# Four transformer layers in one Trainium2 kernel: new engine orders and PSUM banks, key copies and split parts shared otherwise, set-up loads reordered

## Chip, cores and metric

The kernel runs on one core of a Trainium2 chip. The metric is the device time of one execution in microseconds, lower is better. Engines are named as in the profile: PE (TensorE matmul), PEld (TensorE weight load), DVE (VectorE), ACT (ScalarE), POOL (GpSimd), SP (the queue of SyncE, which here only issues DMAs).

## What is computed

`x` has shape (16, 128, 144): 16 batches of 128 tokens with 144 channels. Four conditioned transformer layers follow one another, each with its own weights:

```
ada = silu(c) @ W_ada + b_ada            # (16, 6*144): shift, scale, gate, twice
h = norm(x) * (1 + scale) + shift
q, k, v = split(h @ W_qkv + b_qkv)       # 16 heads of 9 channels
q, k = head_norm(q), head_norm(k)        # layers 1 and 3 only
o = softmax(q k^T / 3) v
x = x + gate * (o @ W_proj + b_proj)
h = norm(x) * (1 + scale2) + shift2
x = x + gate2 * (gelu(h @ W1 + b1) @ W2 + b2)     # 576 hidden
```

Layers 0, 2 and 3 use a layer norm, layer 1 an RMS norm. Layers 1 and 3 also normalise each head's query and key ("normed" below). All is kept near float32 accuracy.

## The kernel before

**Work.** Everything lives in SBUF and PSUM. A batch is one tile of 128 tokens; layers have 16 batches, so there are 64 batch passes `b` (NB) and 32 pair passes `p` (NP), since the MLP works on two batches at once. Each engine runs `for t in range(NP + 7)`, a software pipeline: step `t` handles two batches in attention and one pair in the MLP, each stage some steps behind the one before. The order of the calls inside a step is written out by hand, one list for each engine. Engines meet only through semaphores.

**Attention of one batch b.** DVE makes `hs` (`modulate1`, `modulate2`), POOL splits its last 16 channels into bf16 parts (`split1` to `split4`). PE transposes (`hT`, L625, L626), ACT copies out, and PE computes queries, keys and values (`qkv_mm`, L643, L644). For the scores, queries and keys are each written as three bf16 parts: ACT's `first_part` (L920) writes the rounded part into `stack`, DVE takes the `remainder` (L1196), ACT's `second_part` (L925) rounds that, and POOL's `third_part` (L1567) what is left, once for queries and once for keys. Six slots of 10 columns for each head hold the parts in the combinations that the product needs; DVE fills the repeated slots with two copies (`first_slots`, 640 elements for each row, and `second_slots`, 320, both L1271). PE transposes the stack (`tq` L656, `tk` L670); DVE copies the queries out (`query_stack` L1288); the keys are copied by DVE in layers 0 and 2 (`key_stack` L1295) and by ACT in layers 1 and 3 (L932). PE computes scores in two halves (`query_scores` L686, 60 rows), DVE takes each group's row maximum (`maxima` L1303, four for each batch), POOL splits the maxima (`max1` to `max4`), PE transposes them (`mT_tr` L696), ACT copies (L938), and SP moves these rows into the query stack by DMA (`maxima_rows` L331). Then PE computes the transposed scores minus the maximum (`key_scores` L709, 63 rows), ACT takes the exponential (`exps` L946, four for each batch), and PE multiplies by the values (`values` L726, tiles of 128 rows by 32 columns, each of four heads in its own column group). After that `copy_oT` (ACT), `ob` (PE L739), `sums` and `divided` (DVE, writes `o`, L1318, L1324), `oT_tr` (L750, L751), `copy_otA`/`copy_otB` (ACT), `proj` (L762, L763), `gate` (DVE L1334) and `add1` (POOL).

**Kinds of matmul.** `query_scores` and `key_scores` use the array as two tiles of 64 rows, `values` as four tiles of 32 columns; all other matmuls use the whole array.

**MLP of a pair.** `stats2`, `moments2`, `variance2`, `root2`, `modulate2_1`, `modulate2_2`, `split2_1` to `split2_4`, `h2T` (L778, L780), `fc1` (L795, L796, five chunks), `gelu` (ACT L998, with a table load before and after), `fc2` (L809, in four pieces), `gate2`, `add2`.

**Head norm.** DVE computes 1/sqrt on 64 columns for two batches in 12 small steps (`guard`, `halve_exponent`, `guess`, then three rounds of the three-step `newton`, L1240, L1243, L1245), interleaved with other work, then `normalised` (L1260) twice.

**Banks.** All eight PSUM banks are shared. The constants `HT_BANK` ... `F_BANK` say which bank each product of an even or odd batch uses. Before PE writes a bank, an `..._after` function waits until the bank's last reader is done; for example `qkv_mm` of an odd batch writes bank 0 after `ob_read(b - 5)`, which is `divided` of that batch. These functions are derived from the order and the banks.

**Set-up.** SP issues the loads of the conditioning weights (`load_ada`, 128 rows and 17 rows of 3456 bytes for each layer), of the first weights and so on; ACT issues all four loads of `x`. PE runs `FIRST_FILL` dummy matmuls, then for layers 0 and 1 (q = 0) and again for 2 and 3 (q = 1) the conditioning products, each followed by `ADA_FILL` dummies of 512 columns. ACT (`gates`) and DVE (`conditioning`) finish them into `m_sb`; SP stores them to `mod_scratch` in HBM and loads them back, broadcast over the partitions (`load_mod`, 442 KB each, for a pair and a half layer). DVE does `first_statistics` of all 16 batches before its loop. `split_weights` and `centre_weights` are DVE work on the next layer's weights, put at the end of steps 2 to 5, 11 to 14, 17 to 22 and of step 23.

Of the kernel before, what the change touches and what calls it, by code (L numbers as in the profile page):

```python
# [22 lines left out]
L = 4  # L23
# [5 lines left out]
KB = CR + 1  # L29
KS = 6 * CR + 3  # L30
# [24 lines left out]
Q_STEPS = 12  # L55
FIRST_FILL, ADA_FILL = 12, 2
# [3 lines left out]
HT_BANK = 3, 5  # L60
QKV_BANK = 1, 0
TQ_BANK = 4, 7
TK_BANK = 3, 2
MT_BANK = 7, 1
AV_BANK = 6, 5
OB_BANK = 0, 6
OT_BANK = 4, 4
PJ_BANK = 3, 4
S_BANK = (2, 3, 4, 6), (5, 3, 2, 5)
K_BANK = (7, 6, 7, 5), (5, 3, 2, 7)  # L70
T2_BANK, W_BANK = 6, 2
F_BANK = 4, 6, 7
KT_DVE = ()


def build(nc, x_in, cT, wcat, wlast, masks, wproj, w2cat, aff, qkaff, ident, out):
    scratch = nc.dram_tensor("mod_scratch", (B, L, ACOLS), F32, kind="Internal").ap()
    ctx = ExitStack()
    with ctx:
# [6 lines left out]
        def sems(*names):  # L86
# [67 lines left out]
        ada_b = mod1[0:KB, B // 2:B, :].rearrange("p b c -> p (b c)").rearrange("p (l c) -> p l c", l=L)  # L154
# [5 lines left out]
        s_b = sb("s_b", [KB, 2 * B])  # L160
# [25 lines left out]
        x1_rdy, rem_rdy, x2_rdy, x3q_rdy, x3k_rdy, slots1, slots2, tq_pe, tk_pe, qT_sb, kT_dve, kT_act = sems(  # L186
            "x1_rdy", "rem_rdy", "x2_rdy", "x3q_rdy", "x3k_rdy", "slots1", "slots2", "tq_pe", "tk_pe", "qT_sb",
# [93 lines left out]
        def _(sp):  # L281
# [7 lines left out]
            load_w(sp, 0)  # L289
            load_ada(sp, 2)  # L290
            load_ada(sp, 3)
            def next_ws(l):

                sp.wait_ge(ws_step, 3 * l - 1)
                load_ws(sp, l)

            def keep_mod(l):

                for half in range(2):
                    row = 2 * B * (2 * (l % 2) + half)  # L300
                    sp.dma_start(scratch[:, l, half * 3 * C:(half + 1) * 3 * C], m_sb[row:row + B, l // 2, :]
                                 ).then_inc(mod_out[l > 0], 16)

            for q in range(2):
                sp.wait_ge(ada_mod, 2 * (q + 1))
                sp.wait_ge(ada_gate, 2 * (q + 1))
                keep_mod(2 * q)
                keep_mod(2 * q + 1)
                if q == 0:
                    sp.wait_ge(mod_out[0], 32)  # L310
                    for half in range(2):
                        for j in range(PAIRS // 2):
                            load_mod(sp, 0, half, j)
            sp.dma_start(qk_g[:], qkaff[:, 0, :].partition_broadcast(P)).then_inc(ld_qk, 16)
            sp.dma_start(qk_b[:], qkaff[1, 1, :].partition_broadcast(P)).then_inc(ld_qk, 16)
            sp.wait_ge(ada_mm, 2)
            for half in range(2):
                for j in range(PAIRS // 2, PAIRS):
                    load_mod(sp, 0, half, j)
            load_w(sp, 1)  # L320
            next_ws(1)
            sp.wait_ge(mod_out[1], 32 * (L - 1))

# [47 lines left out]
        def _(pe):  # L371
# [1440 lines left out]
```

## Time and profile before

| | us |
|---|---|
| median of 3 runs (684.89 to 686.67) | 684.94 |
| the profiled execution's own time | 685.45 |
| its span | 683.7 |
| PE busy | 602.2 |
| DVE busy | 545.8 |
| ACT busy | 483.1 |
| POOL busy | 392.9 |

The span is the time from the first to the last instruction of the profiled execution; its own time has 1.8 us more around it. Busy shares are averages over stages with different limits. The profile's rows name a line of the kernel, the engine, the operation and output<-input.

### The profile page before, as it was taken

The numbers are of one execution on the slowest core, as the hardware profiler recorded it, in microseconds if no ns is written. First come the engines' busy times: TensorE is split into PE (matmuls) and PEld (weight loads), VectorE is DVE, ScalarE is ACT, GpSimd is POOL, SyncE is SP. The second block draws the span as 40 slices with busy tenths as digits, with TensorE's granted clock in tenths as the row PEclk, the third lists the DMA queues.
The fourth block names the chain that finished last, engine by engine and source line by source line (L and its number), as shares of the span: only waits on it lengthen the run. The fifth ranks groups of instructions, "written<-read, shape, count | busy, mean of one in ns | idle before, by whom it ended". The sixth has DMA issues, their size and how long they took to land.

```text
span 683.7 us, 22141 instructions
## 1 busy us (share of the span) xinstructions
PE 602.2 (88%) x7312; PEld 428.9 (63%) x7312; DVE 545.8 (80%) x1639; ACT 483.1 (71%) x1159; POOL 392.9 (57%) x1100
## 2 busy tenths in 40 slices
PE   4357779999999989989999999999999999999976
PEld 1034557676666667766777666676666666776655
DVE  1566787787989899999888888787999999999622
ACT  0024556777788888888876776767788889888744
POOL 3043344445666666666666544445777888885522
PEclk7567999999999999999999999999999999999989
DMA  9391000111111111221112112201111101000000
GB/s 272 119 391 54 2 30 20 37 55 56 55 56 55 56 56 35 84 80 55 56 56 55 55 55 79 76 23 52 57 56 54 57 29 29 4 12 3 12 28 27
DMA packets 29325, 41.75 MB, mean 61 GB/s; under 512 B 5454, under 2 KB 27086, under 8 KB 29214
## 3 DMA queue, kind: packets, MB, share of 16 engines
q1 hardware_dynamic: 26958, 39.09, 18.0%
q10 hardware_dynamic: 2256, 1.25, 0.7%
q8 instruction: 62, 1.02, 0.6%
q14 instruction: 49, 0.40, 0.2%
HBM read 38.14 MB, written 1.40 MB: 58 GB/s over the span
## 4 chain that ended last, share of the span: by engine, by line
PE 64%; DVE 15%; issue 8%; DMA 4%; ACT 4%; POOL 3%; SPq 2%; DVEq 0%; ACTq 0%; POOLq 0%
PE bank L809 11%; PE bank L726 9%; PE bank L795 8%; PE bank L643 5%; PE bank L656 4%; PE bank L709 4%; PE bank L686 4%; DMA mod<-in_wcat 2%; PE bank L670 2%; PE bank L762 2%; DVE mx L1303 2%; PE bank L796 2%; PE bank L763 2%; DMA qkT<-mT 2%; ACT e L946 2%
## 5 line engine op out<-in xcount | busy, mean ns | idle before, releaser
L1303 DVE TENSOR_REDUCE mx<-bank 128x4 f32<-128x512 f32 x256 | 166.3, 680 | 21.9 <-PE bank L686 21.4
L946 ACT ACTIVATE e<-bank 128x512 f32<-128x512 f32 x256 | 138.6, 601 | 31.6 <-PE bank L709 30.1
L809 PE MATMUL bank<-w,gT 128*128 128x144 f32 (+1 forms) x640 | 106.1, 298 | 0.0
L726 PE MATMUL bank<-e,v 128*32 128x128 f32 x2048 | 84.7, 285 | 14.7 <-ACT e L946 14.7
L795 PE MATMUL bank<-h2A,wa 128*128 128x256 f32 x320 | 93.1, 387 | 1.6 <-ACT h2A L972 1.6
L809 PEld LDWEIGHTS bank<-w,gT 128*128 128x128 f32 (+1 forms) x640 | 85.4, 190 | 6.3
L1567 POOL TENSOR_TENSOR stack<-rem,stack 128x144 bf16<-128x144 f32 x128 | 57.9, 473 | 52.2 <-ACT stack L925 52.0
L643 PE MATMUL bank<-wa,hA 128*128 128x432 f32 x128 | 62.1, 568 | 11.6 <-DVE o L1324 10.9
L726 PEld LDWEIGHTS bank<-e,v 128*32 128x32 f32 x2048 | 50.1, 111 | 32.4 <-issue 21.6
L1582 POOL TENSOR_TENSOR m<-mx,zeros 128x16 bf16<-128x16 f32 x64 | 17.1, 267 | 89.7 <-DVE mx L1303 89.7
L998 ACT ACTIVATE gT<-bank 128x512 f32<-128x512 f32 (+1 forms) x96 | 48.6, 523 | 18.1 <-PE bank L796 16.9
L686 PEld LDWEIGHTS bank<-qkT 60*128 60x128 bf16 x1024 | 31.1, 94 | 47.6 <-issue 45.8
L686 PE MATMUL bank<-qkT 60*128 60x128 bf16 x1024 | 51.0, 217 | 8.8 <-DVE mx L1303 4.3
L795 PEld LDWEIGHTS bank<-h2A,wa 128*128 128x128 f32 x320 | 49.5, 193 | 14.1 <-ACT h2A L972 1.8
L709 PE MATMUL bank<-qkT 63*128 63x128 bf16 x1024 | 51.4, 221 | 6.9 <-DMA qkT<-mT 6.7
L1271 DVE COPY stack<-stack 128x640 bf16<-128x640 bf16 (+1 forms) x128 | 44.9, 353 | 14.3 <-ACT stack L925 13.9
L1288 DVE COPY qkT<-bank 128x1024 bf16<-128x1024 bf16 x64 | 44.0, 688 | 14.6 <-PE bank L656 13.0
L709 PEld LDWEIGHTS bank<-qkT 63*128 63x128 bf16 x1024 | 30.5, 95 | 34.0 <-DMA qkT<-mT 23.1
L796 PE MATMUL bank<-h2B,ws 99*128 99x256 bf16 x160 | 43.9, 274 | 0.0
L656 PE MATMUL bank<-idb,stack 128*128 128x128 bf16 x512 | 40.0, 221 | 2.1 <-POOL stack L1567 1.0
L982 ACT ACT_TABLE_LOAD x32 | 41.1, 1283 | 0.6
L986 ACT ACT_TABLE_LOAD x31 | 39.8, 1283 | 0.5
(146 smaller groups left out, 1481.2 us busy)
## 6 DMA issues: line engine op xcount, KB each, us to landing
mod<-mod_scratch SPq DMA_DIRECT2D x64, 432.0 KB, 4.6
wa<-in_wcat SPq DMA_DIRECT2D x4, 576.0 KB, 7.1
qkT<-mT SPq DMA_DIRECT2D x128, 6.0 KB
mod<-in_wcat SPq DMA_DIRECT2D x4, 432.0 KB
ws_raw<-in_wlast SPq DMA_DIRECT2D x4, 414.6 KB
w<-in_w2cat SPq DMA_DIRECT2D x4, 360.0 KB, 9.3
x<-in_x ACTq DMA_DIRECT2D x4, 288.0 KB, 12.6
out_x<-x SPq DMA_DIRECT2D x8, 144.0 KB, 1.9
```

Source lines behind the costliest of these rows:

```text
L643: pe.matmul(dst, hA[:, par, :], wa[:, w, QKV:QKV + 3 * C], start=True, stop=False)
L656: tr = pe.transpose(bank_b[TQ_BANK[par]][:, i * P:(i + 1) * P], stack[:, par, 2 * i:2 * i + 2, :], idb[:])
L686: mm = pe.matmul(bank[S_BANK[par][2 * h + half]][:, a * T:(a + 1) * T], qT[r, u, i, :], kT[r, u, i, :], start=True, stop=True)
L709: mm = pe.matmul(bank[K_BANK[par][2 * h + half]][:, a * T:(a + 1) * T], kT[r, u, i, :], qT[r, u, i, :], start=True, stop=True)
L726: mm = pe.matmul(bank[AV_BANK[par]][VW * a:VW * (a + 1), h * T:(h + 1) * T], v_flat[:, at_head:at_head + VW], e[:, par, g * GRP + a, :], s ...
L795: pe.matmul(dst, wa[:, w, cols], h2A[:, par, :], start=True, stop=False)
L796: pe.matmul(dst, ws[:, w, cols], h2B[:, par, :], start=False, stop=True).then_inc(fc1_pe[c], 1)
L809: mm = pe.matmul(bank[W_BANK][:, u * C:(u + 1) * C], gT[0:k, par, c, u * T:(u + 1) * T], w2[0:k, w, c, :], start=(c == 0), stop=(c == FC - 1))
L946: act.activation(e[:, par, g * GRP:(g + 1) * GRP, :], bank[K_BANK[par][g]][:], ACT.Exp, scale=float(D) ** -0.5).then_inc(e_rdy[g], 1)
L998: act.activation(gT[0:m, p % 2, cs, :], bank[F_BANK[k]][0:m, 0:width], ACT.Gelu_apprx_tanh if p < 2 * PAIRS else ACT.Gelu).then_inc(gelu_r ...
L1303: dve.tensor_reduce(mx[:, par, g * GRP:(g + 1) * GRP], bank[S_BANK[par][g]][:].rearrange("p (h k) -> p h k", k=T), AX_X, ALU.max).then_inc ...
L1567: pool.tensor_tensor(slots[:, of, k, 0:D], heads(rem[:, par, :])[:, of, :], slots[:, of, 3, 0:D], ALU.subtract).then_inc((x3q_rdy, x3k_rdy ...
```

## The change

Nothing is computed at another precision of storage and all stages stay. What changes:

- **Orders.** The lists of calls of a step are new on all four compute engines. On PE the 64-row and 32-column matmuls stand together more often. `proj` of an odd batch moves from the middle of its step to the start of the next one.
- **Banks.** New bank constants, and with them new `..._after` waits: `qkv_mm` of an even batch now follows `av_read(b - 4)`, of an odd batch `pj_read(b - 6)` (the `gate` of that batch).
- **Split parts.** `second_slots` on DVE is gone. The key slots are renumbered so that the repeated slots are neighbours, and ACT's `second_part` writes both of its slots at once, 576 elements for each row where it wrote 288. `first_slots` still copies 640.
- **Key copies.** `KT_DVE = (0,)`: in layers 1 and 3 DVE copies the keys of even batches, ACT those of odd ones.
- **Head norm.** 10 steps in place of 12: one round of `newton` and one four-step round of higher order (`halley`).
- **Set-up.** The 17-row loads become 32-row ones. SP loads the conditioning weights of all layers before the first weights, and the last three quarters of `x` after them. ACT stores layer 0's conditioning, waits for the stores, and loads the first four pairs back; SP issues the other first loads inside its loop. `ADA_FILL` is 10 in place of 2. Of `first_statistics` three quarters move to the ends of steps 0 to 2.

```
-Q_STEPS = 12
-FIRST_FILL, ADA_FILL = 12, 2
+Q_STEPS = 10
+CUBE = (3 / 8) ** 0.5
+FIRST_FILL, ADA_FILL = 12, 10
-HT_BANK = 3, 5            TQ_BANK = 4, 7     TK_BANK = 3, 2     MT_BANK = 7, 1
-AV_BANK = 6, 5            OB_BANK = 0, 6     OT_BANK = 4, 4     PJ_BANK = 3, 4
-S_BANK = (2, 3, 4, 6), (5, 3, 2, 5)          K_BANK = (7, 6, 7, 5), (5, 3, 2, 7)
-T2_BANK, W_BANK = 6, 2    F_BANK = 4, 6, 7   KT_DVE = ()
+HT_BANK = 6, 3            TQ_BANK = 7, 3     TK_BANK = 6, 4     MT_BANK = 6, 7
+AV_BANK = 1, 6            OB_BANK = 4, 7     OT_BANK = 5, 5     PJ_BANK = 6, 0
+S_BANK = (3, 7, 4, 6), (5, 7, 3, 4)          K_BANK = (3, 6, 7, 4), (5, 3, 2, 7)
+T2_BANK, W_BANK = 4, 2    F_BANK = 2, 5, 2   KT_DVE = (0,)
 def load_ada(eng, l):
-    eng.dma_start(ada_b[:, l, :], wcat[l, P:P + KB, ADA:])...     # KB = 17
+    eng.dma_start(ada_b[:, l, :], wcat[l, P:P + KA, ADA:])...     # KA = 32
 # SP, set-up
-    load_ws(sp, 0); load_w(sp, 0); load_ada(sp, 2); load_ada(sp, 3)
+    load_ws(sp, 0); load_ada(sp, 2); load_ada(sp, 3); load_w(sp, 0); load_x(sp, 1..3)
 # ACT, set-up
+    gates(0)
+    act.wait_ge(ada_gate, 1); act.wait_ge(ada_mod, 2)
+    keep_mod(act, 0)
+    act.wait_ge(mod_out[0], 32)
+    for j in range(PAIRS // 2):
+        load_mod(act, 0, 0, j)
+    gates(1)
 # tq and tk
-    pe.wait_ge(slots2, b + 1)
+    pe.wait_ge(x2_rdy, b + 1)
 # ACT second_part
-    act.copy(stack[:, b % 2, :, 3 * SW:3 * SW + D], heads(rem[:, b % 2, :])).then_inc(x2_rdy, 1)
+    dst = bass.AP(stack, at, [[4 * H * HW, P], [H * HW - SW, 2], [HW, H], [SW, 2], [1, D]])
+    src = bass.AP(rem, b % 2 * 2 * C, [[4 * C, P], [C, 2], [D, H], [0, 2], [1, D]])
+    act.copy(dst, src).then_inc(x2_rdy, 1)
 # PE, one step: order before
-key_scores(2t-5,1) query_scores(2t-4,1) key_scores(2t-5,0) qkv_mm(2t-1) query_scores(2t-4,0)
-oT_tr(2t-6) values(2t-5,0) h2T(t-5) values(2t-5,1) tq(2t-3) tk(2t-3) ob(2t-5) proj(2t-6)
-fc1(t-5,0) query_scores(2t-3,1) mT_tr(2t-4) fc1(t-5,1..4) query_scores(2t-3,0) oT_tr(2t-5)
-fc2(t-5,0,(0,1,2)) key_scores(2t-4,0) fc2(t-5,0,(3,4)) hT(2t) proj(2t-5) key_scores(2t-4,1)
-fc2(t-5,1,(0,1,2)) values(2t-4,0) mT_tr(2t-3) fc2(t-5,1,(3,4)) hT(2t+1) values(2t-4,1)
-tq(2t-2) tk(2t-2) ob(2t-4) qkv_mm(2t)
 # and now
+proj(2t-7) key_scores(2t-5,0) query_scores(2t-4,1) key_scores(2t-5,1) qkv_mm(2t-1)
+values(2t-5,0) query_scores(2t-4,0) oT_tr(2t-6) h2T(t-5) values(2t-5,1) tq(2t-3) fc1(t-5,0)
+ob(2t-5) fc1(t-5,1..2) mT_tr(2t-4) tk(2t-3) fc1(t-5,3..4) proj(2t-6) query_scores(2t-3,1)
+query_scores(2t-3,0) fc2(t-5,0,(0,1,2)) key_scores(2t-4,0) fc2(t-5,0,(3,4)) oT_tr(2t-5)
+fc2(t-5,1,(0,1,2)) hT(2t) key_scores(2t-4,1) values(2t-4,0) hT(2t+1) fc2(t-5,1,(3,4))
+mT_tr(2t-3) values(2t-4,1) tk(2t-2) tq(2t-2) ob(2t-4) qkv_mm(2t)
 # DVE, the start of a step, before and now
-modulate1(2t) sums(2t-6) stats2(2t-7) divided(2t-6) modulate1(2t+1) modulate2(2t)
-maxima(2t-4, 2) maxima(2t-4, 3) second_slots(2t-3) ...
+modulate1(2t) divided(2t-6) query_stack(2t-4) modulate2(2t) gate(2t-7) modulate1(2t+1)
+maxima(2t-4, 3) stats2(2t-8) maxima(2t-4, 2) first_slots(2t-3) ...
 # DVE, the end of a step, before and now
-... remainder(2t-1) first_slots(2t-1) query_stack(2t-2) key_stack(2t-2)
+... remainder(2t-1) key_stack(2t-2) sums(2t-4)
 # ACT, the start of a step, before and now
-key_stack(2t-4) copy_qk(2t-2) exps(2t-5,2) exps(2t-5,1) squares(2t-2) copy_qk(2t-1)
-squares(2t-1) exps(2t-5,0) exps(2t-5,3) ...
+copy_qk(2t-2) squares(2t-2) exps(2t-5,0) exps(2t-5,1) exps(2t-5,3) copy_qk(2t-1)
+exps(2t-5,2) squares(2t-1) ...
```

## Rows read from the trace of the kernel before

**Rows 1.** The page: GB/s that the DMA engines moved, in 40 slices of 17.1 us.
```profile
GB/s 272 119 391 54 2 30 20 37 55 56 55 56 55 56 56 35 84 80 55 56 56 55 55 55 79 76 23 52 57 56 54 57 29 29 4 12 3 12 28 27
```
**Rows 2.** Windows: stretch, its length, busy PE, PEld, DVE, ACT, POOL, clock, DMA.
```profile
360.00:400.00 40.00, 38.52 (x493) 28.32 (x492) 32.20 (x97) 29.14 (x74) 20.79 (x65) 1.00 0.18 48
...
520.00:560.00 40.00, 38.03 (x476) 27.10 (x474) 38.44 (x114) 35.10 (x82) 32.73 (x83) 1.00 0.16 51
```
**Rows 3.** Chain of waits in order of time: start, duration, what.
```profile
340.48 0.74 PE bank L809 x6
...
453.77 0.74 PE bank L809 x6
...
473.00 0.74 PE bank L809 x6
...
607.29 0.77 PE bank L809 x6
```
**Rows 4.** Who waited for whom: us in total, times, longest.
```profile
PE bank L726 <- ACT e L946: 14.7, 17, 1.2
...
PE bank L643 <- DVE o L1324: 10.9, 12, 1.4
```
**Rows 5.** Timeline of PE in one step: start, duration of the run.
```profile
171.47 0.22 PE L626 MATMUL bank<-idb,bs 128*99 128x128 bf16 x1
171.62 0.64 PE L726 MATMUL bank<-e,v 128*32 128x128 f32 x16
...
174.71 0.39 PE L686 MATMUL bank<-qkT 60*128 60x128 bf16 x8
174.93 0.39 PE L709 MATMUL bank<-qkT 63*128 63x128 bf16 x8
...
181.71 0.27 PE L796 MATMUL bank<-h2B,ws 99*128 99x256 bf16 x1
181.91 0.40 PE L686 MATMUL bank<-qkT 60*128 60x128 bf16 x8
182.24 0.23 PE L696 MATMUL bank<-idb,m 128*128 128x128 bf16 x1
...
183.53 0.27 PE L796 MATMUL bank<-h2B,ws 99*128 99x256 bf16 x1
183.64 0.59 PE L795 MATMUL bank<-h2A,wa 128*128 128x256 f32 x2
```
**Rows 6.** Groups of instructions by line and form: busy us, mean ns.
```profile
L925 ACT CAST stack<-rem 128x288 bf16<-128x288 f32 x64 | 33.2, 520 | 4.9 <-DVE rem L1196 4.8
...
L1271 DVE COPY stack<-stack 128x640 bf16<-128x640 bf16 x64 | 23.0, 360 | 0.0
...
L1271 DVE COPY stack<-stack 128x320 bf16<-128x320 bf16 x64 | 22.2, 346 | 14.3 <-ACT stack L925 13.9
L1295 DVE COPY qkT<-bank 128x1024 bf16<-128x1024 bf16 x32 | 21.8, 681 | 0.2 <-PE bank L670 0.2
...
L1243 DVE TENSOR_TENSOR qt<-qt,qrs 128x64 f32<-128x64 f32 x48 | 13.8, 288 | 1.1
```
**Rows 7.** Timeline of the first 40 us, all engines.
```profile
13.90 1.67 PE L385 MATMUL bank<-mod,s_a 128*32 128x432 f32 x8 [8.22 <-DMA mod<-in_wcat]
...
17.10 1.03 PE L375 MATMUL bank<-busy 128*128 128x512 bf16 x2
...
19.05 1.73 SPq L301 DMA_DIRECT2D mod_scratch<-m_sb  x4
...
27.41 1.67 PE L385 MATMUL bank<-mod,s_a 128*32 128x432 f32 x8 [9.28 <-DMA mod<-in_wcat]
...
27.74 4.47 SPq L261 DMA_DIRECT2D mod<-mod_scratch  x8
...
36.77 0.65 DVE L1169 SCALAR_TENSOR_TENSOR hs<-x,mv,mod 128x144 f32<-128x144 f32 x2
```
**Rows 8.** Windows as in rows 2, of set-up.
```profile
24.00:26.00 2.00, 0.00 (x0) 0.00 (x0) 0.73 (x1) 0.00 (x0) 0.00 (x0) 0.50 0.07 28
```

More of the change, by code:

```diff
@@ L29 @@
 KB = CR + 1
+KA = 2 * CR
 KS = 6 * CR + 3
@@ L288, in _ @@
             load_ws(sp, 0)
-            load_w(sp, 0)
             load_ada(sp, 2)
             load_ada(sp, 3)
+            load_w(sp, 0)
+            for q in range(1, 4):
+                load_x(sp, q)
             def next_ws(l):
@@ L295, in next_ws, with first_loads @@
                 load_ws(sp, l)
[L297 to L315, printed above, removed]
-            sp.wait_ge(ada_mm, 2)
[L317 to L322, printed above, removed]
+            sp.wait_ge(ada_mod, 2)
+            sp.wait_ge(ada_gate, 2)
+            keep_mod(sp, 1)
+            sp.wait_ge(ada_mod, 4)
+            sp.wait_ge(ada_gate, 4)
+            for l in range(2, L):
+                keep_mod(sp, l)
+            sp.wait_ge(ada_mm, 2)
+            sp.wait_ge(mod_out[0], 32)
+            def first_loads(t):
+                if t < PAIRS // 2:
+                    load_mod(sp, 0, 0, PAIRS // 2 + t)
+                if t < PAIRS:
+                    load_mod(sp, 0, 1, t)
+                if t == 0:
+                    next_ws(1)
+                elif t == 1:
+                    sp.dma_start(qk_g[:], qkaff[:, 0, :].partition_broadcast(P)).then_inc(ld_qk, 16)
+                    sp.dma_start(qk_b[:], qkaff[1, 1, :].partition_broadcast(P)).then_inc(ld_qk, 16)
+                elif t == 2:
+                    load_w(sp, 1)
+                elif t == 3:
+                    sp.wait_ge(mod_out[1], 32 * (L - 1))
             def maxima_rows(b):
@@ L814, in _ @@
             for t in range(NP + 7):
+                proj(2 * t - 7)
+                key_scores(2 * t - 5, 0)
+                query_scores(2 * t - 4, 1)
                 key_scores(2 * t - 5, 1)
-                query_scores(2 * t - 4, 1)
-                key_scores(2 * t - 5, 0)
                 qkv_mm(2 * t - 1)
+                values(2 * t - 5, 0)
                 query_scores(2 * t - 4, 0)
                 oT_tr(2 * t - 6)
-                values(2 * t - 5, 0)
                 h2T(t - 5)
@@ L866, in _, with gates @@
             act.activation(s_b[0:CR, 0:B], c_b[:], ACT.Silu).then_inc(silu_done, 1)
-            for q in range(1, 4):
-                load_x(q)
-            for q in range(2):
+            def gates(q):
                 act.wait_ge(ada_mm, q + 1)
@@ L1133, in _ @@
             conditioning(1)
-            for q in range(1, 4):
-                first_statistics(q)
             dve.wait_ge(set_stack, 1)
@@ L1426, in _ @@
-                modulate2(2 * t + 1)
+                divided(2 * t - 6)
+                query_stack(2 * t - 4)
+                modulate2(2 * t)
+                gate(2 * t - 7)
+                modulate1(2 * t + 1)
+                maxima(2 * t - 4, 3)
+                stats2(2 * t - 8)
+                maxima(2 * t - 4, 2)
+                first_slots(2 * t - 3)
+                modulate2(2 * t + 1)
+                square_sums(2 * t - 2)
+                maxima(2 * t - 4, 0)
+                square_sums(2 * t - 1)
@@ L1433, in _ @@
+                sums(2 * t - 5)
+                halley(t - 1, 0)
+                halley(t - 1, 1)
+                halley(t - 1, 2)
+                divided(2 * t - 5)
+                halley(t - 1, 3)
                 query_stack(2 * t - 3)
                 key_stack(2 * t - 3)
-                newton(t - 1, 0, 2)
-                sums(2 * t - 5)
+                normalised(2 * t - 2)
+                normalised(2 * t - 1)
+                gate(2 * t - 6)
+                moments1(t - 7, 0)
@@ L1480, in _ @@
                     centre_weights(3)
+                if t < 3:
+                    first_statistics(t + 1)
         @block.gpsimd
@@ L1489, in _, with first_root @@
             pool.wait_ge(set_ones, 2)
-            for q in range(4):
+            def first_root(q):
                 of = slice(4 * q, 4 * q + 4)
```

407 lines of the change are left out of this document (200 added, 207 removed).

## The prediction, made before the changed kernel was run

> **What bounds the kernel now.** I read the windows first. In a stretch of layer 2 PE is busy 38.5 of 40 us and DVE 32.2; in a stretch of layer 3 PE is busy 38.0 and DVE 38.4 [rows 2]. So layers 0 and 2 are bound by PE, while in layers 1 and 3 PE and DVE are both nearly full and each waits a little for the other. Then the chain of waits in order of time, which gives the length of a step: the same piece of `fc2` returns after 453.77 - 340.48 = 113.3 us for six steps of layer 2 (18.9 us each) and after 607.29 - 473.00 = 134.3 us for seven steps of layer 3 (19.2 us each) [rows 3]. Third, the waits: PE stands 14.7 us for exponentials ahead of `values` and 10.9 us for `divided` ahead of `qkv_mm` [rows 4]; PE's other long waits lie in set-up. Last, the timeline of the first 40 us: the first instruction of the layers, `modulate1` of batch 0, starts at 36.77 us [rows 7]. The span is thus about 37 us of set-up, 32 steps of 17 to 20 us, and a tail of half-empty steps.
>
> **The change part by part.** The sum is made against the profiled execution's own time, 685.45 us; the median of the runs shown, 684.94, is 0.5 us less.
>
> *Set-up.* The conditioning products of q = 0 start at 13.90 and those of q = 1 only at 27.41, both behind a load [rows 7]. Between them the DMA engines are nearly idle: at 24 to 26 us their share is 0.07, about one engine of sixteen (0.0625), moving 28 GB/s [rows 8]. That is the pattern of a transfer that one engine carries alone. Four 17-row loads of 59 KB are 235 KB, which at 28 GB/s take 8.4 us; so they are what is late. The Trainium skill ("DMA: Bandwidth & Descriptors", why a DMA increments its semaphore by 16) says that a DMA is cut over the largest number of engines up to 16 that divides its rows, which makes one engine for 17 rows and sixteen for 32; the trace agrees for 17 rows (share 0.07), and no row here shows 32. If only the byte count mattered, the 32-row loads would be later, not earlier.
>
> With all engines at work I take the rate of the first slice, 272 GB/s [rows 1]. Ahead of q = 0 stand the first quarter of `x` (295 KB), the identity (66 KB) and two layers of conditioning weights with 32 rows (1.1 MB): 1.5 MB, 5.5 us, plus 2 us until the first bytes: about 8 us. Ahead of q = 1 stand 3.3 MB: about 14 us. From the first product to the store of layer 0's conditioning it took 19.05 - 13.90 = 5.1 us [rows 7], so the stores go out at 13 us. They took until 27.74, when the loads back start: after four issues of 1.73 us in total, 7.0 us of landing. On ACT's queue there is less ahead of them: 2 to 7 us. Then four loads back at 4.47 / 8 = 0.56 us each, 2.2 us. ACT's `gates(1)` is queued behind this new wait, and DVE's `conditioning(1)` and `modulate1` behind `gates(1)`: 13 + 0.9 issue + 2 to 7 + 2.2 + 0.6 + 1.0 = 20 to 25 us. PE is no later: 8 + 3.3 of products, ten dummies at 0.52 (two took 1.03), 5.2, and 3.3 more is 20. The mod load itself lands beside the rest. The three later quarters of `first_statistics` (before, q = 1 was stored at about 27.41 + 5.1 = 32.5, and these fill the 4.3 us from there to 36.77) go behind steps that are still waiting for their data, where I count them at nothing; uncovered they would give back 4.3. `modulate1` comes at 24 instead of 36.8. I take **-13**, between -8 and -17. The first weights now stand behind 3.3 MB of others and land at about 18 us, ahead of their first use. PE's eight more dummies after each product can only keep the clock up, which stood at 0.50 at 24 us [rows 8]; nothing is counted for that.
>
> *Kinds of matmul.* A 256-column bf16 run of one matmul is followed by another full-array matmul after 0.11 us (183.53 to 183.64), by a 64-row one after 0.20 (181.71 to 181.91): entering costs 0.09. Eight 64-row matmuls followed by eight more take 0.22 (174.71 to 174.93), followed by a full-array one 0.33 (181.91 to 182.24): leaving costs 0.11. Entering the 32-column kind: 128 columns, which by the same rate are 0.055, take 0.15 (171.47 to 171.62): 0.10 [rows 5]. The old list has ten excursions from the full array in a step (six of 64 rows, four of 32 columns), 20 changes. The new one has seven, 14 changes, and inside two of them a direct change between the two tile kinds, which no row shows: between 0 (as cheap as none) and 0.2 each (out and in again); I take 0.1, one change. 20 - 16 = 4 changes at 0.1 us are 0.4 us for a step, with ends 0.2 and 0.6. The Trainium skill ("TensorEngine Tiling (Array Packing)", key properties) says that changing the tiling mode drains the array; the trace agrees on the size for full to tiled and back (0.09 to 0.11), and by that rule the direct change costs one such drain, the value taken. In the 15 steps of layers 0 and 2 that PE bounds this is 15 x 0.4 = **-6**; in layers 1 and 3 it only lengthens PE's wait for DVE.
>
> *DVE in layers 1 and 3.* Removed for each step: two `second_slots` at 0.346 = 0.69, and two small steps of the root at about 0.29 = 0.58; added: one key copy, 0.68 [rows 6]. Net -0.6. Those means hold some waiting, so the lower end is about -0.3. `first_slots` keeps 640 elements at 0.36; were its new pattern twice as slow, +0.7 for a step. I take -0.5 x 16 steps = **-8**, ends +3 and -10. In layers 0 and 2 DVE loses 0.69 that nobody waited for.
>
> *ACT and POOL.* ACT's `second_part` doubles from 288 to 576 elements: 0.52 becomes between 0.52 and 1.04 [rows 6], I take 0.8, twice in a step. With ACT busy 29 of 40 us in layer 2 [rows 2] this is covered, unless it delays `third_part` and so `tq`; that place lies over a microsecond ahead of its use in the new list. In layers 1 and 3 one key copy in two leaves ACT, a larger piece than what comes. Nothing counted.
>
> *Waits of PE.* The new list asks for `values(2t-5, 0)` after both of its exponentials can be done: ACT now takes groups 0 and 1 first, and PE places `qkv_mm` in front. The 14.7 us of that wait go, mostly in steps where DVE is nearly as late. `qkv_mm(2t-1)` no longer waits for `divided` but for `gate(2t-7)`. The 10.9 us [rows 4] of that wait lie in steps whose DVE list ends with weight work, and part comes back at `query_scores`, whose `query_stack` now stands early in the next DVE step. Of the 25.6 us I take a third: **-8**, ends 0 and -20. The tail keeps its depth of steps; I take 0, +-2.
>
> Sum: -13 - 6 - 8 - 8 = -35; 685.45 - 35 = 650.4, minus 0.5 for the median: **650 us**.
>
> **Rivals.**
> *A, only set-up gains.* The old steps are nearly full on both engines, so a saved 0.5 us may turn into another wait in the ring of engines (DVE, POOL, PE, ACT, DMA rows and back). For it: PE idles only 1.5 to 2 us in 40 [rows 2], and every list is new. Against: the saved pieces lie on the full engines themselves. Time: 685 - 13 = 672.
> *B, everything goes.* Layer 3's DVE floor is 38.4 / 40 x 19.2 - 0.5 = 18.0 us for a step, which gives at most 1.2 x 16 = 19; in layers 0 and 2 PE's idle 1.5 of 40 (0.7 a step) and the 0.4 of kinds give 1.1 x 15 = 16.5; set-up 15: 685 - 50.5 = 635. For it: orders and banks are all new, so any of the old waits may go. Against: it needs two engines without a gap.
> *C, slower: a new wait at `gate(2t-7)`.* PE reaches `qkv_mm(2t-1)` about 1.4 us after the step's start (`proj`, four passes of 144 columns, estimated at 0.5 from the 0.59 of two of 256; three 64-row runs at 0.22 and two changes [rows 5]). On DVE `gate` stands behind `modulate1` (0.33 [rows 7]), `divided` and `modulate2` (144 columns too, taken alike) and `query_stack` (a copy as large as the 0.68 of the keys [rows 6]), and takes 0.33 itself: 2.0 us. If DVE ends its step with PE or later, PE waits. Each 0.1 us in a step costs 3.2 us over 32 steps. It decides against the change when the wait passes 35 / 32 = 1.1 us for a step, that is when DVE starts its step 0.5 us after PE; at 1.5 us the time is 650 + 48 = 698. Against: DVE's last instruction waits only for `ob`, which PE finishes one `qkv_mm`, nearly a microsecond, before its own step ends.
> *D, the loads of set-up do not come earlier* (32 rows as slow, or the stores wait as before): 685 - 22 = 663.
>
> **How the numbers follow.** Chances: forecast 0.58, A 0.14, B 0.10, C 0.08, D 0.10. The likeliest case's own range is 642 to 660. The range for 8 in 10 reaches into A and B: 635 to 675. Within 0.3% (2 us) is what a measurement of this kernel tells from no change. Faster 0.89, same 0.03, slower 0.08: all of C is slower, and of A and D a small part lies near no change.
>
> **What would show it.** Right: the first `modulate1` near 24 us and q = 1's products near 20; 16 changes of kind in a step; steps of about 18.1 us in layer 2 and 18.5 in layer 3; DVE busy lower by about 0.5 us for a step of layer 3; the rows of PE waiting for `o` and `e` gone or small. Wrong: the first `modulate1` after 29 us, a new row of several tens of us in which PE waits for `gated`, `mx` or the rows' DMA, a `first_slots` near 0.7 us, or a direct change of tile kind over 0.2 us.

## The result and the profile after

The changed kernel takes **645.89 us** (median of 4 runs, 645.52 to 648.77) against 685.71 for the kernel before in the same rounds: a ratio of 0.943, 95% interval 0.9403 to 0.9457, or -39.8 us. The forecast was 650, its own range 642 to 660. The profiled execution has a span of 647.0 us.

The page gives PE 596.0 us busy (602.2 before) and DVE 532.3 (545.8). The windows of the kernel after, columns as in [rows 2], which they answer:

```profile
360.00:400.00 40.00, 38.78 (x520) 29.45 (x519) 35.54 (x98) 31.27 (x77) 24.84 (x69) 1.00 0.16 48
520.00:560.00 40.00, 39.23 (x507) 29.96 (x507) 36.25 (x113) 36.21 (x85) 36.99 (x89) 1.00 0.13 37
```

In layer 3 PE was busy 38.0 of 40 us and DVE 38.4; now PE stands at 39.2 and DVE at 36.3. PE is the bound there too. (The same clock time holds other steps than before, so DVE is compared step by step further down.)

The timeline of the first 25 us after, answering to [rows 7]:

```profile
9.38 1.67 PE L400 MATMUL bank<-mod,s_a 128*32 128x432 f32 x8 [3.73 <-DMA mod<-in_wcat]
...
14.59 0.81 ACTq L284 DMA_DIRECT2D mod_scratch<-m_sb  x2
...
16.96 1.40 PE L400 MATMUL bank<-mod,s_a 128*32 128x432 f32 x8
...
19.50 1.95 ACTq L263 DMA_DIRECT2D mod<-mod_scratch  x4
21.49 0.59 ACT L879 ACTIVATE m_sb<-bank 64x144 f32<-64x144 f32 x2 [8.18 <-issue]
...
23.48 0.37 DVE L1186 SCALAR_TENSOR_TENSOR hs<-x,mv,mod 128x144 f32<-128x144 f32 x1 [0.27 <-DMA mod<-mod_scratch]
```

The products of q = 0 start at 9.38 (13.90 before), those of q = 1 at 16.96 (27.41), and the first `modulate1` at 23.48 (36.77).

The waits of PE after, answering to [rows 4]:

```profile
PE bank L698 <- DVE qkT L1313: 12.9, 15, 2.0
...
PE bank L708 <- POOL m L1626: 5.5, 16, 0.8
PE bank L721 <- DMA qkT<-mT: 4.6, 7, 1.1
...
PE bank L738 <- ACT e L965: 0.6, 1, 0.6
```

`values` (L738) had waited 14.7 us for exponentials and waits 0.6. The wait of `qkv_mm` for `o` (10.9) has no row left. The largest is now that of `query_scores` (L698), 12.9 us for DVE's `query_stack` (L1313), which had no such row before.

Steps, from the timeline of PE: start of `h2T` (L790) in four steps, six steps of layer 2 and six of layer 3 apart.

```profile
315.67 0.38 PE L790 MATMUL bank<-idf,hs 128*128 128x128 f32 x2
423.79 0.38 PE L790 MATMUL bank<-idf,hs 128*128 128x128 f32 x2
477.44 0.38 PE L790 MATMUL bank<-idf,hs 128*128 128x128 f32 x2
584.35 0.38 PE L790 MATMUL bank<-idf,hs 128*128 128x128 f32 x2
```

A step of layer 2 takes (423.79 - 315.67) / 6 = 18.0 us (18.9 before), one of layer 3 takes 17.8 (19.2 before).

**Where the time went**, cutting both traces at the first `h2T` and 27 steps later:

| us | before | after | gain |
|---|---|---|---|
| up to the first `h2T` | 104.2 | 96.0 | 8.3 |
| 27 full steps | 515.0 | 488.4 | 26.6 |
| rest | 64.4 | 62.6 | 1.8 |

The gains add up to 36.7 us, the difference of the two profiled spans (683.7 and 647.0). The medians lie 39.8 apart, because the changed kernel's profiled execution was its slowest, 2.9 us above its median.

Taking for each piece of PE's list the shortest distance to the next piece's start seen in any step gives what is called the clean step below, the step without a wait (a wait that comes in every step stays inside it). It is about 17.70 us before and 17.25 after. So the 26.6 us are 27 x 0.45 = 12 of shorter list and 14.6 of waits (37.2 to 22.6).

### The profile page after: what moved, and what is told of

Same layout as the page of the kernel before. It is cut to its first block, busy times and chain, and to the rows that moved or that the text cites. A ratio compares the mean times of both kernels' runs of the same rounds, so it can differ in the third digit from the quotient of the medians.

```text
span 647.0 us, 22112 instructions
## 1 busy us (share of the span) xinstructions
PE 596.0 (92%) x7327; PEld 438.8 (68%) x7328; DVE 532.3 (82%) x1559; ACT 488.3 (75%) x1143; POOL 404.7 (63%) x1100
## 4 chain that ended last, share of the span: by engine, by line
PE 65%; DVE 16%; issue 7%; POOL 6%; DMA 3%; ACT 1%; SPq 1%; DVEq 0%; POOLq 0%; ACTq 0%
PE bank L807 10%; PE bank L738 9%; PE bank L821 8%; PE bank L655 7%; PE bank L698 5%; DVE mx L1328 4%; PE bank L682 4%; PE bank L721 4%; PE bank L668 3%; PE bank L808 3%; DVE qkT L1320 2%; DVE qkT L1313 2%; PE bank L775 2%; PE bank L774 2%; PE bank L751 2%
## 5 line engine op out<-in xcount | busy, mean ns | idle before, releaser
L807 PE MATMUL bank<-h2A,wa 128*128 128x256 f32 x320 | 97.0, 395 | 1.6 <-ACT h2A L991 1.6
L738 PE MATMUL bank<-e,v 128*32 128x128 f32 x2048 | 84.6, 284 | 1.2 <-DVE mx L1328 0.6
L1593 POOL TENSOR_TENSOR stack<-rem,stack 128x144 bf16<-128x144 f32 x128 | 66.5, 520 | 16.0 <-ACT stack L944 16.0
L738 PEld LDWEIGHTS bank<-e,v 128*32 128x32 f32 x2048 | 49.2, 111 | 28.5 <-issue 21.5
L655 PE MATMUL bank<-wa,hA 128*128 128x432 f32 x128 | 64.2, 585 | 0.5 <-ACT hB L901 0.3
L698 PE MATMUL bank<-qkT 60*128 60x128 bf16 x1024 | 46.8, 221 | 14.4 <-DVE qkT L1313 12.9
L807 PEld LDWEIGHTS bank<-h2A,wa 128*128 128x128 f32 x320 | 49.1, 193 | 10.9 <-ACT h2A L991 2.2
L698 PEld LDWEIGHTS bank<-qkT 60*128 60x128 bf16 x1024 | 30.5, 95 | 30.7 <-DVE qkT L1313 16.4
L944 ACT CAST stack<-rem 128x576 bf16<-128x576 f32 x64 | 49.3, 770 | 1.2 <-DVE rem L1213 0.9
L1313 DVE COPY qkT<-bank 128x1024 bf16<-128x1024 bf16 x64 | 43.5, 680 | 0.6 <-PE bank L668 0.6
L682 PE MATMUL bank<-idb,stack 128*128 128x128 bf16 x512 | 40.1, 222 | 2.5 <-ACT hB L901 2.5
L668 PE MATMUL bank<-idb,stack 128*128 128x128 bf16 x512 | 40.3, 223 | 1.8 <-DVE mx L1328 1.3
```

The lines of the kernel that those rows point to most:

```text
L655: pe.matmul(dst, hA[:, par, :], wa[:, w, QKV:QKV + 3 * C], start=True, stop=False)
L668: tr = pe.transpose(bank_b[TQ_BANK[par]][:, i * P:(i + 1) * P], stack[:, par, 2 * i:2 * i + 2, :], idb[:])
L682: tr = pe.transpose(bank_b[TK_BANK[par]][:, i * P:(i + 1) * P], stack[:, par, H + 2 * i:H + 2 * i + 2, :], idb[:])
L698: mm = pe.matmul(bank[S_BANK[par][2 * h + half]][:, a * T:(a + 1) * T], qT[r, u, i, :], kT[r, u, i, :], start=True, stop=True)
L738: mm = pe.matmul(bank[AV_BANK[par]][VW * a:VW * (a + 1), h * T:(h + 1) * T], v_flat[:, at_head:at_head + VW], e[:, par, g * GRP + a, :], s ...
L807: pe.matmul(dst, wa[:, w, cols], h2A[:, par, :], start=True, stop=False)
```

## The experiments

All medians below are of 4 to 10 runs. The kernel before stood beside them at 684.9 to 685.6.

**The changed kernel again** (`e0_after`).

> The changed kernel once more, as the reference for the runs beside it. Expected: 645 to 646 us and a profile whose steps are all at full clock; the profiled execution on record was 3 us slower than the others, and if that was its lower granted clock around 240 us, the steps there are now shorter by about 2 us in all. If those steps are as long as before, the 3 us lie elsewhere.

Measured: 645.49 us, 0.9422 (0.9363 to 0.948). The 27 steps again take 488.4 us, so the difference of this profile from the first (2.1 us) lies elsewhere: 0.4 up to the first `h2T` (95.5) and 1.7 in the rest (61.0 against 62.6). A difference of 2 us in the rest of two profiles thus says nothing of an edit. The differences below are taken from this run.

**17-row loads put back** (`e1_rows17`).

```
-ada_b = mod1[0:KA, ...    load_ada: wcat[l, P:P + KA, ADA:]    # 32 rows
+ada_b = mod1[0:KB, ...    load_ada: wcat[l, P:P + KB, ADA:]    # 17 rows
```

> The changed kernel with its four 32-row conditioning loads back at 17 rows, all else as changed. Theory (17 rows go through one DMA engine, 32 through all sixteen): the products of q = 1 start at 22 to 26 us in place of 17, modulate1 of batch 0 at 28 to 31 in place of 23.5, and the time is 4 to 8 us longer than the changed kernel. Rival (what counted was the order of the loads and who issues them): the first modulate1 stays within 1 us of 23.5 and the time within 1 us.

Measured: 653.63 us, 0.9529 (0.9475 to 0.9583), 8.1 slower, at the upper end of the theory. Its timeline, and a window (columns as in [rows 2]) between the two products:

```profile
13.78 1.67 PE L400 MATMUL bank<-mod,s_a 128*32 128x432 f32 x8 [6.94 <-DMA mod<-in_wcat]
...
22.92 0.93 PE L400 MATMUL bank<-mod,s_a 128*32 128x432 f32 x8 [1.74 <-DMA mod<-in_wcat]
...
29.45 0.37 DVE L1186 SCALAR_TENSOR_TENSOR hs<-x,mv,mod 128x144 f32<-128x144 f32 x1 [1.95 <-DMA mod<-mod_scratch]
```

```profile
18.00:20.00 2.00, 2.00 (x7) 0.66 (x5) 1.93 (x11) 0.00 (x0) 0.00 (x0) 0.50 0.11 35
```

Between 18 and 20 us the DMA engines are again nearly idle (share 0.11, 35 GB/s) while the loads of q = 1 are awaited; PE's 2.00 us are dummies. The 17-row loads cost the new kernel 6.0 us at `modulate1` (23.48 to 29.45) and 6.9 at the first `h2T` (95.5 to 102.4).

**Only the 32 rows, in the kernel before** (`e4_before_rows32`).

```
-KB = CR + 1 rows in load_ada, ada_b, s_b      # wcat has C + 1 rows
+KA = 2 * CR rows                               # wcat has P + KA rows
```

> The kernel before with nothing changed but 32 rows in place of 17 in its four small conditioning loads. Theory (one engine): q = 1's products start at 17 to 19 us in place of 27.4, modulate1 at 26 to 29 in place of 36.8, and the time is 7 to 10 us shorter than before. Rival (order of the loads): q = 1's products still start after 24 us, and less than 2 us are gained.

Measured: 675.56 us, 0.9855 (0.9802 to 0.9908), 10.1 faster, as the theory had it, though q = 1 and `modulate1` come a little later than it said. Its timeline (lines are one further on), and a window while q = 1 is awaited (columns as in [rows 2]):

```profile
9.12 1.67 PE L386 MATMUL bank<-mod,s_a 128*32 128x432 f32 x8 [2.85 <-DMA mod<-in_wcat]
...
20.28 1.67 PE L386 MATMUL bank<-mod,s_a 128*32 128x432 f32 x8 [6.93 <-DMA mod<-in_wcat]
...
29.63 0.65 DVE L1170 SCALAR_TENSOR_TENSOR hs<-x,mv,mod 128x144 f32<-128x144 f32 x2
```

```profile
18.00:20.00 2.00, 0.00 (x0) 0.00 (x0) 1.91 (x2) 0.00 (x0) 0.00 (x0) 0.50 0.66 218
```

One edit brings q = 0 from 13.90 to 9.12, q = 1 from 27.41 to 20.28 and `modulate1` from 36.77 to 29.63. A quarter of the whole gain is to be had by it alone. The other 6 us at `modulate1` (29.63 to 23.48) come with the rest of the new set-up: the order of the loads, who stores and loads back, and the moved statistics. No run takes these apart.

**Two dummies instead of ten** (`e2_fill2`, `-ADA_FILL = 10`, `+ADA_FILL = 2`).

> The changed kernel with 2 dummy matmuls after each conditioning product in place of 10. Theory (the dummies buy nothing, since the clock is back at half between 36 and 54 us anyway, and cost nothing, since ScalarE comes to gates(1) later than PE): within 1 us of the changed kernel, first modulate1 within 0.7 us of 23.5. Rival (they shorten q = 1's products, 2.3 us against 3.3, and keep the clock for the first matmuls of the layers): 1 to 3 us longer.

Measured: 645.67 us, 0.9417 (0.936 to 0.9473). The products of q = 1 then run at the lower clock (1.67 us, 1.40 with the dummies), and `modulate1` still starts at 23.48: what it waits for is the load back. The dummies neither bring nor cost time, as the theory had it.

**Four exchanges in PE's list** (`e3_kinds`): 22 changes of kind in place of 16.

```
-proj(2t-7)  key_scores(2t-5,0)
+key_scores(2t-5,0)  proj(2t-7)
-query_scores(2t-4,0)  oT_tr(2t-6)
+oT_tr(2t-6)  query_scores(2t-4,0)
-proj(2t-6)  query_scores(2t-3,1)
+query_scores(2t-3,1)  proj(2t-6)
-hT(2t)  key_scores(2t-4,1)
+key_scores(2t-4,1)  hT(2t)
```

> The changed kernel with four pieces of PE's list exchanged with a neighbour that shares no bank and no wait with it, so that the kinds of matmul alternate more: proj(2t-7) now between the first two runs of scores, oT_tr(2t-6) between values and query_scores, proj(2t-6) between the two query_scores, hT(2t) between key_scores and values. That is 6 more changes of kind in a step (22 in place of 16). Theory (each change about 0.1 us on PE whatever the next kind): the shortest step of PE grows by 0.55 to 0.65 us from 17.3, and the time by 12 to 19 us, less than 32 x 0.6 because steps with slack on PE hide some. Rival 1 (steps end by DVE nearly everywhere, the kinds were not the gain): under 4 us. Rival 2 (a direct change between the two tile kinds had cost nothing): the two direct changes that are broken up add 0.2 each, the step grows by 0.8.

Measured: 688.93 us, 1.0047 (1.0023 to 1.007), 0.5% slower than the kernel before and outside both the theory and the rivals. That is 43 us for 6 changes, where my price of a change gives 16. Something else was in it, so I split it.

**The first exchange alone** (`e9_cover`).

> Of the four exchanges that cost 43 us together, this kernel has only the first: proj(2t-7) goes behind key_scores(2t-5, 0) on PE. 2 changes of kind more for a step (18 instead of 16), and what else it does: key_scores, the first reader of the rows that SP moves by DMA, now comes first in the step with nothing in front of it, and qkv_mm, which waits for the gate of proj's batch, does not get farther from proj. Theory (position, not kind): most of the 43 us is here, as waits of key_scores for the rows (0.3 in every step) and of DVE for proj: 20 to 32 us slower than the changed kernel, 665 to 677. Rival (kinds cost twice what I took, 0.2 each): 2 x 0.2 x 27 = 11, 656. The predicted price of kinds alone: 2 x 0.1 x 27 = 5, 651.

Measured: 658.65 us, 0.9618 (0.9596 to 0.964), 13.2 slower. Its PE timeline in a layer 3 step, and then the same place in the changed kernel:

```profile
496.87 0.35 PE L656 MATMUL bank<-ws,hB 99*128 99x432 bf16 x1
497.55 0.40 PE L721 MATMUL bank<-qkT 63*128 63x128 bf16 x8 [0.34 <-DMA qkT<-mT]
497.88 0.51 PE L774 MATMUL bank<-wa,otA 128*128 128x144 f32 x2
498.23 0.41 PE L775 MATMUL bank<-wb,otB 128*128 128x144 f32 x2
```

```profile
473.79 0.41 PE L774 MATMUL bank<-wa,otA 128*128 128x144 f32 x2
474.04 0.41 PE L775 MATMUL bank<-wb,otB 128*128 128x144 f32 x2
474.38 0.40 PE L721 MATMUL bank<-qkT 63*128 63x128 bf16 x8
...
474.83 0.39 PE L721 MATMUL bank<-qkT 63*128 63x128 bf16 x8
...
476.26 0.65 PE L738 MATMUL bank<-e,v 128*32 128x128 f32 x16
476.84 0.40 PE L698 MATMUL bank<-qkT 60*128 60x128 bf16 x8
```

The clean step grows by 0.66 us. Of that 0.34 is `key_scores` waiting for the rows that SP moves, which `proj` had covered; it comes in every step and so is inside the shortest one. The two changes are 0.2, and `proj`'s first pair of matmuls takes 0.35 instead of 0.25 when it follows 64-row tiles. The time rises by less than 27 x 0.66 = 17.8, since other waits shrink (23 to 15 us). The position costs more than its two changes of kind, as the theory had it, but 13.2 us is less than the 20 to 32 that it gave, and nearer to the rival's 11.

**The other three exchanges** (`e10_kinds20`): 20 changes, as many as before.

> The other three of the four exchanges: oT_tr ahead of query_scores(2t-4, 0), proj(2t-6) between the two halves of query_scores(2t-3), hT(2t) between key_scores(2t-4, 1) and values(2t-4, 0). 6 of the 6 added changes less the 2 of the first exchange: 20 changes in a step, as many as the kernel before has, against 16. proj(2t-7) stays in front. Theory (position was the large part of the 43): PE's shortest step goes from 17.25 to 17.65 - 17.95 (4 changes of 0.1, and up to 0.1 more for the first full-array matmul in f32 behind tiles), and the time 8 to 20 us above the changed kernel, 654 to 666. Rival (kinds at 0.2 or more each): shortest step 18.1 or more, time 667 or more. If the changes of kind cost nothing in a full step: 645 to 648.

Measured: 675.15 us, 0.9852 (0.9823 to 0.9882), 29.7 slower; 13.2 and 29.7 add up to the 43. The clean step goes from 17.24 to 17.88 (the shortest step that occurred, from 17.32 to 17.96). The same stretch of PE in a step:

```profile
514.40 0.64 PE L738 MATMUL bank<-e,v 128*32 128x128 f32 x16
514.98 0.33 PE L762 MATMUL bank<-idf,o 128*128 128x128 f32 x1
...
515.34 0.40 PE L698 MATMUL bank<-qkT 60*128 60x128 bf16 x8
515.67 0.44 PE L790 MATMUL bank<-idf,hs 128*128 128x128 f32 x2
515.95 0.27 PE L792 MATMUL bank<-idb,bs 128*99 128x128 bf16 x2
```

`h2T` (L790 to L792) takes 0.28 here and 0.22 in the changed kernel, where full-array work stands ahead of it. `hT` grows alike (0.11 to 0.16) and `proj` by 0.10. So the three exchanges are 4 x 0.11 of changes and 0.06 + 0.05 + 0.10 of slower first f32 matmuls: 0.65, or 0.16 for each change. That is 17.5 us over 27 steps. The rest is waits: 3 us more in the 27 steps (`query_scores` of the odd batch now comes 0.6 us earlier in the list; its waits for `query_stack` are 15.5 us in 21 times over the whole run, 11.9 in 15 in `e0_after`), 3.8 up to the first `h2T`, 1.5 in the tail, and about 4 that no profile shows: this kernel's median lies 2.5 above its profiled run, the other's 1.2 below its own. Neither theory held whole: the clean step stayed within the first (17.65 to 17.95), the time came out as the second said (667 or more). The 20 changes of this order also cost more than the 20 of the kernel before, whose clean step is 17.70: what stands behind the change counts too.

**DVE's copy of the second slots put back** (`e6_second_slots`: ACT writes 288 elements, DVE copies the rest, 2 x 0.35 us a step).

```
-ACT: dst [.., [H*HW-SW, 2], [HW, H], [SW, 2], [1, D]]      # 576
+ACT: dst [.., [H*HW, 2], [HW, H], [1, D]]                  # 288
+DVE: first_slots(b); second_slots(b)                       # tq, tk wait for slots2
```

> The changed kernel with the second slot of each pair copied by VectorE again (320 elements, right behind first_slots) and ScalarE writing 288 elements in place of 576. Theory (VectorE bounds or nearly bounds layers 1 and 3 and waits for ScalarE's part at that place): 5 to 12 us longer, steps of layer 3 0.3 to 0.7 us longer. Rival (ScalarE's longer part was as dear as the copy): within 2 us.

Measured: 655.56 us, 0.9552 (0.9511 to 0.9593), 10 slower, as the theory had it. The 27 steps take 494.8 us, 6.4 more, nearly all of it waits (23 to 29 us); most of the remainder is in the rest behind them (64.1 against 61.0), of which up to 2 can be chance.

**12 root steps** (`e7_newton3`, three rounds of `newton` instead of `newton` and `halley`).

> The changed kernel with three rounds of newton (12 small steps) in place of one newton and one halley (10 steps). Theory (VectorE bound in normed layers): two more small steps of 0.23 us in each of 16 steps, 3 to 8 us longer. Rival (the small steps lie in VectorE's waits, PE bounds layer 3 too): under 1 us.

Measured: 653.64 us, 0.9517 (0.9473 to 0.9562), 8 slower, at the upper end of the theory. The 27 steps take 495.8 us, 7.4 more; the six of layer 3 take 18.18 each instead of 17.81.

**ACT copies all keys of layers 1 and 3** (`e5_act_keys`, `-KT_DVE = (0,)`, `+KT_DVE = ()`).

> KT_DVE = (): in layers 1 and 3 ACT copies the keys of both batches, as in the kernel before; DVE has one copy of 0.69 less in 16 steps, ACT one more. In layer 3 PE is busy 39.2 of 40 us, DVE and ACT 36.2 each, so neither is full. Theory (PE bounds layer 3 now, the share between DVE and ACT is worth little): 643 to 650. Rival 1 (DVE still sets the pace of layers 1 and 3, weight work above all): 0.69 less for a step brings up to 0.3 x 16 = 5 back: 640. Rival 2 (ACT is late with the keys, as its exponentials stand in front of the copy): key_scores waits, 0.3 to 0.7 in 16 steps, 651 to 657.

Measured: 643.67 us, 0.9403 (0.9372 to 0.9434); not told apart from the changed kernel. In its trace the three steps of layer 1 with weight work are 3.2 us shorter together, those of layer 3 equal (17.86 and 17.81). So less DVE work helps where weight work comes on top, in layer 1, and no longer in layer 3.

**DVE's weight work elsewhere in its step** (`e8_ws_moved`: ahead of `gate2(t-5)`; `e11_ws_keys`: ahead of `key_stack(2t-2)`).

```
 e8:  ... moments1(t-7,1) | split_weights / centre_weights | gate2(t-5) variance1(t-7) ...
 e11: ... remainder(2t-1) | split_weights / centre_weights | key_stack(2t-2) sums(2t-4) ...
```

> The changed kernel with the weight work of VectorE (split_weights, centre_weights) moved from the end of its step to just ahead of gate2, where VectorE waits 26.4 us in all for fc2. Theory (at the end of the step this work delays query_stack of the next step, and PE stands 0.4 to 2.0 us at query_scores in each such step): those waits shrink to under 0.5 us in the non-normed layers and to under 1 us in layer 1, and the time is 5 to 10 us shorter than the changed kernel. Rival (VectorE is full in those steps, so the work only moves its delay to remainder and the key copy): within 2 us, with a new wait at tk or fc2 of the same size.

> The changed kernel with DVE's weight work (in 13 steps) neither at the end of its step nor ahead of gate2(t-5), but ahead of key_stack(2t-2), behind the last products that POOL waits for. Moved ahead of gate2 it brought 4 us and left waits of PE for POOL's m of 0.9 to 1.4 in layer 1. Theory: here POOL is not late and key_stack(2t-2) mostly waits for PE's tk anyway, so those waits fall: 637 to 641. Rival (query_stack is late again, as at the end of the step, since only key_stack and sums now stand behind the weight work): 643 to 647.

Measured: 641.31 us, 0.9361 (0.9328 to 0.9394), and 639.57 us, 0.9343 (0.9305 to 0.9382). Both beat the changed kernel by 4 to 6 us; the two are not told apart. The intervals lie apart from that of the result (0.9403 to 0.9457), not from the wider one of `e0_after` (0.9363 to 0.948), but the traces leave no doubt: the 27 steps take 482.9 and 483.8 us, and 488.2 to 488.7 in all four profiles with the changed kernel's lists (`after`, `e0`, `e1`, `e2`). The 5 to 10 us expected of `e8` were not reached. The waits of PE, first with the work ahead of `gate2`, then ahead of `key_stack`:

```profile
PE bank L708 <- POOL m L1626: 10.4, 17, 1.3
...
PE bank L698 <- DVE qkT L1313: 4.4, 8, 1.2
```

```profile
PE bank L698 <- DVE qkT L1313: 8.3, 13, 1.4
PE bank L708 <- POOL m L1626: 4.7, 14, 0.7
```

(The weight work stands in 15 steps, not in 13.) The wait moves between the two places: ahead of `gate2` it frees `query_stack` (12.9 to 4.4) and holds up POOL's `m` (5.5 to 10.4); ahead of `key_stack` it lies between, with the smaller sum.

## Why the prediction was right, point by point

- **What bounds the kernel: right.** Both lists mattered: `e6` adds 0.5 us to DVE's busy time in a step and `e7` adds 0.7 in layer 3, and they cost 10 and 8 us; adding 0.65 to PE's list costs 17.5 and more (`e10`).
- **Set-up, -13: right at `modulate1`, mis-sized at the end.** 36.77 - 23.48 = 13.3, but only 8.3 are left at the first `h2T`. (q = 1's products start at 16.96 and not near 20, but what `modulate1` waits for is the load back.) The sum had the missing piece: the moved quarters of `first_statistics`, counted at nothing, "uncovered they would give back 4.3". The chain of waits after shows two of the three uncovered, 2.5 us:

```profile
35.69 0.85 DVE st L1132 x4
36.57 0.39 DVE mv L1136 x4
...
56.05 0.85 DVE st L1132 x4
56.92 0.39 DVE mv L1136 x4
```

  The rest is in part the clock. These windows go from the first `modulate1` to the first `h2T`, in the kernel before, `e4`, the changed kernel and `e5` (columns as in [rows 2]):

```profile
36.77:104.22 67.45, 49.87 (x588) 31.85 (x589) 47.81 (x120) 29.50 (x89) 26.61 (x93) 0.81 0.30 106
...
29.63:98.60 68.97, 51.67 (x589) 32.90 (x589) 48.10 (x120) 29.46 (x89) 26.53 (x93) 0.78 0.30 104
...
23.48:95.96 72.48, 53.23 (x588) 32.90 (x589) 50.44 (x136) 32.14 (x88) 31.40 (x96) 0.79 0.32 100
...
23.08:93.06 69.98, 51.67 (x592) 31.86 (x590) 50.37 (x136) 32.19 (x88) 31.17 (x97) 0.85 0.35 103
```

  `e4` has the calls of the kernel before and took 1.5 us more at a mean granted clock of 0.78 instead of 0.81; `e5` has the calls of the changed kernel here (its edit touches layers 1 and 3 alone) and took 2.5 less at 0.85 instead of 0.79. At like clocks (0.78 and 0.79) the new calls take 3.5 us more, with 16 more DVE instructions, the moved statistics, and 2.3 us more of DVE's busy time. So of the 5.0 given back about 3.5 are the new lists and 1.5 the clock, to about half a us: `e0` and `e2` took 72.1 and 72.6 at 0.76 and 0.79.

- **The 17-row loads: right.** The share of 0.07 [rows 8] was read as one engine. `e1` and `e4` show from both sides that the row count is what makes these loads late; that it is one engine rests on the share. By the Trainium skill ("DMA: Bandwidth & Descriptors", why a DMA increments its semaphore by 16) the largest number of engines that divides the rows is used, and the 32-row loads now agree: at 18 to 20 us, while q = 1 is awaited, the share in `e4` is 0.66 with 218 GB/s (0.11 and 35 in `e1`), and q = 0, which waits for two such loads too, comes 4.8 us earlier in `e4`.
- **Kinds of matmul, -6: the mechanism right, mis-sized.** The price for a step was 0.4 and the list is 0.45 shorter; how much of that is changes of kind and how much other parts of the order, such as a shorter first `h2T` pair, was not taken apart. But I counted 15 of the steps, where PE was the bound. PE is now the fuller engine in layers 0, 2 and 3; only in layer 1 is DVE (38.6 of 40 us against 37.3 at 200 to 240). The shorter list is 27 x 0.45 = 12 over all the steps, and still 9.5 without the six of layer 1. The direct change of tile kind costs one change, as taken: `values` to `query_scores` takes 0.58 (476.26 to 476.84), just as `values` to a full-array `oT_tr` (514.40 to 514.98). The Trainium skill's rule ("TensorEngine Tiling (Array Packing)", key properties), that changing the mode drains the array, agrees.
- **DVE in layers 1 and 3, -8: right in kind, the removed pieces priced too low.** Put back, the two removed pieces cost 10 and 8, more than the 8 that I gave them with the added key copy. The means over the whole run hid this: in the six full steps of layer 3 `second_slots` took 0.55 us and not 0.35, and DVE's busy time there fell by 2.0 us a step (109.6 to 97.6 in all), not by 0.5. The key copy costs about 2 (`e5`, within the uncertainty). One part of that fall was not foreseen: two DVE instructions of the old list ran beside long POOL work. In one step of layer 3 before (504.46 to 523.53; count, busy, mean ns):

```profile
L1375 DVE SCALAR_TENSOR_TENSOR hs<-hs,rstd,mod 128x144 f32<-128x144 f32 x2 | 1.5, 774 | 0.0
...
L1391 DVE TENSOR_TENSOR x<-x,gated 128x288 f32<-128x288 f32 x1 | 1.0, 1009 | 0.0
```

  and in the same step after (477.44 to 495.13):

```profile
L1400 DVE SCALAR_TENSOR_TENSOR hs<-hs,rstd,mod 128x144 f32<-128x144 f32 x2 | 0.7, 360 | 0.0
...
L1416 DVE TENSOR_TENSOR x<-x,gated 128x288 f32<-128x288 f32 x1 | 0.4, 443 | 0.0
```

  With them DVE's busy time in this step fell by 1.7 us (18.42 to 16.68). It is a matter of three steps of layer 3: over the whole run the two lines changed little (29.8 to 28.3 us), because the add now takes 0.71 in ten steps of layers 0 and 2, where it runs beside POOL's `third_part`.
- **ACT and POOL, nothing: right.** `second_part` takes 0.77 us for 576 elements (0.8 taken), and no wait of PE names it. `first_slots` stayed at 0.36, so the doubt that its new pattern might be slower falls.

```profile
L944 ACT CAST stack<-rem 128x576 bf16<-128x576 f32 x64 | 49.3, 770 | 1.2 <-DVE rem L1213 0.9
...
L1306 DVE COPY stack<-stack 128x640 bf16<-128x640 bf16 x64 | 22.7, 355 | 0.0
```

- **Waits of PE, -8: right in place; its size can't be told from the DVE term.** Of the two named waits 25.0 of 25.6 us went, and what came back stood where the text put it, at `query_scores` (12.9 us). Over the 27 steps the waits fell by 14.6. But a shorter DVE list also shows as shorter waits of PE, so the 14.6 answer this term and the one before together, 16.
- **The tail, 0 +-2: it gave 1.8**, within what two profiles of one kernel differ by.
- **Rivals.** A falls: more than 26 us came from the steps. B's floor for layer 3 was 18.0 and the steps are at 17.8, since DVE's busy time fell by more than the 0.5 taken; but layers 1 and 2 keep waits. C falls: no wait of PE names `gated`. What came closest to it is DVE waiting for `proj` ahead of `gate`, 17.4 us in 16 times; no wait of PE names what follows from it. D falls by the timeline.

The terms as forecast and found: set-up -13 and -8.3; the steps -22 (6 + 8 + 8) and -26.6; the tail 0 and -1.8. The -36.7 of the profiles against the forecast's -35 is near by some luck: two errors of about 5 us have opposite signs. Set-up gave too little, and the shorter PE list gave twice its 6.

**Open:** the 4 us of `e10`'s median that its profile doesn't show; how the 6 us at `modulate1` beyond the row count divide; and how the 14.6 us of waits divide between orders, banks and the shorter DVE list, since no run has the old banks or waits with the new lists.

## What to carry to other kernels

Check the row count of each small DMA in a profile's idle stretch: a share of about one engine's shows a load that will not spread, and padding its rows bought 10 us here for a few lines. When two engines are both nearly full, an instruction saved on the second still pays (10 and 8 us here), and so does the order: in the list of the fuller one, keep ahead of each instruction that waits on a DMA something that doesn't, and group matmuls of a kind, at 0.1 to 0.16 us for every change. Rare long work (here the weights' split) belongs ahead of the instruction of its engine that waits anyway.

## What the runs showed of the hardware

- The first full-array f32 pair after tiles is slower: `h2T` 0.28 instead of 0.22, `hT` 0.16 instead of 0.11, `proj` 0.35 instead of 0.25. A change of kind so costs up to 0.2 us in all, the 0.1 at its border included.
- A DVE add of 288 f32 elements (`add2`, before and after) took 1.01 us in the three steps where POOL's product of `qy` on 288 elements (L1552 of the kernel before) ran beside it, 0.71 in the ten where `third_part` (L1593 after) did, and 0.42 to 0.55 in all others.
- ACT's bf16 copy of twice the elements costs 1.5 times as much: 0.52 and 0.77 us.
